# A four-layer graph network in one kernel: start-up work moved to TensorE and straight-to-place loads, an epsilon add moved to ScalarE, every engine's order and every PSUM bank laid out anew

## The chip, the cores and the metric

The kernel runs on 1 core of one Trainium2 chip. The metric is the device time of one execution, in microseconds (us), lower is better. Three runs of the kernel before are given; one more execution was profiled.

## The reference, cut to what matters

`x` is (32, 256, 256): 32 batches of 256 nodes with 256 features. `adj` is one (256, 256) matrix for all. Four layers follow each other, each with a residual and a layer norm:

```
x = layernorm(x + L0(x, adj))   # 4-head graph attention, elu, 1-head graph attention, elu, feed-forward, layernorm
x = layernorm(x + L1(x, adj))   # deg * (x Wi^T + b) + adj (x Wj^T)
x = layernorm(x + L2(x, adj))   # 8-head masked self-attention
x = layernorm(x + L3(x, adj))   # as L1, with other weights
```

The graph attention needs, per head, the logits `f1[n] + f2[m]`, with `f1 = (x W) a[:256]` and `f2 = (x W) a[256:]`. The kernel folds `W a` into two "coefficient weights" per head once, and gets f1, f2 from x by one small product. A layer norm is `(x - mean) / sqrt(var + 1e-5)`.

## The kernel before, in words

**Tiling.** A batch is 256 rows, as two tiles of 128 partitions. Most products are done to nearly full precision out of fp32r matmuls: each operand is split into a rounded upper part and the remainder (`_h` and `_l`), and `product3` issues h·h, h·l and l·h. The upper part is an ACT copy out of PSUM (`feats_copy`, `probs_t_1`, `x1t_upper`, ...), the lower part a DVE subtraction (`feats_lower`, `probs_t_lower_1`, ...) or a POOL one (`xt_lower`, `heads_lower`).

**Pipeline.** There is no scheduler. Each engine's block has an `iteration(i)`, a list of `on(i, shift, step, ...)` written out by hand, and runs it for i from 0 to 38. A step with shift s works on batch i - s, so four batches are under way at a time, and each engine issues its steps strictly in the order of its list. Waits on semaphores stand within the steps. PSUM's 8 banks are shared by a table (`BANKS`): each bank has a fixed cycle of tiles, and a step on TensorE waits till the tile before it in its bank was read (`vacant`). SP's list issues the loads of `xt` and `x` and the store of each batch.

**The chain through the norms.** `statistics` on DVE (L840, L844) gives mean and variance of a row, adds epsilon (`var_eps`, L847), POOL raises it to the power -0.5 (`inverse_root`, L338), DVE applies it (`apply_norm`, L852). There are five norms per batch. After the feed-forward (`feed_forward_2`, L1191 and L1193) come `feed_forward_sum` (L861), norm 0, `scale_gamma` (POOL, L346), `residual_1` (POOL, L351), norm 1 and then `turn_x1` on TensorE (L1094 with x). `own_and_messages_3` (L1079 with x3t) is followed by `messages_3` on DVE (L882, L883) and `aggregate_3` (L1210) on TensorE. `attention_sum` (L922) writes x3 from the attention's output, and may do so only when the store of the batch before has landed, since the last layer's result lies in the same buffer.

**Start-up.** Weights land in work buffers of the pipeline, are split into parts there, and the buffers are then used by the first batches. `setup_0` forms the coefficient weights of the 4 heads on DVE by 16 multiply-and-reduce instructions (L689), `setup_1` those of the second attention by another 16, and POOL forms `wout_l` (L300) meanwhile. `setup_2` splits the weights of layers 1 to 3 (POOL: `qkv_l`, L306). TensorE waits for all of `setup_1` ahead of `turn_1` 3 of batch 0, and for all of `setup_2` ahead of `coeff_rows_2` of batch 0 (L1171).

```
            def setup_2():
                pe.wait_ge(hi_3, 5)
                pe.wait_ge(lo_3, 3)
                pe.wait_ge(l1_lo, 1)
                pe.wait_ge(loaded_4, 16 * N_4)
                pe.wait_ge(lo_4, 1)
```

## Time and profile before

| | |
|---|---|
| median of 3 runs | 1815.33 us (1806.9, 1815.33, 1815.65) |
| profiled execution, its own time | 1811.12 us |
| its span, first to last instruction | 1809.3 us |
| PE busy / DVE / ACT / POOL | 1692.5 / 1450.2 / 1272.4 / 994.3 us |
| mean granted TensorE clock | 0.970 |
| matmuls, DVE, ACT, POOL instructions | 13440, 4787, 3405, 940 |

PE is the matmul engine, PEld its weight loads, which run beside it. "Busy" of a group sums its instructions; PE's matmuls overlap, so the distance between two starts, and not the duration of a matmul, is what one costs. Idle time is booked to the instruction that it ended with, and to what released it.

### The profile page before, as it was taken

The page shows a single profiled execution, that of the slowest core. Times are in us where ns is not written, and L with a number is a line of the kernel's source. Part 1 is how long each engine was busy: PE and PEld are TensorE (multiplying, and loading weights), DVE is VectorE, ACT ScalarE, POOL GpSimd, SP SyncE. Part 2 cuts the span into 40 slices and gives each one's busy share as a digit, 9 for nine tenths or more (in the row PEclk, how much of TensorE's full clock was granted, in tenths as well). Part 3 has the DMA queues.
Part 4 walks back from the last instruction along what each step waited for, and adds up shares of the span by engine and source line. Part 5 has one row for each costly group of instructions (what it writes and reads, how often), then busy time and mean ns, then how long its engine had stood idle before and what let it go on. Part 6 is the DMA issues. An engine that isn't in the chain of part 4 may idle for free.

```text
span 1809.3 us, 41013 instructions
## 1 busy us (share of the span) xinstructions
PE 1692.5 (94%) x13440; PEld 1482.8 (82%) x13440; DVE 1450.2 (80%) x4787; ACT 1272.4 (70%) x3405; POOL 994.3 (55%) x940
## 2 busy tenths in 40 slices
PE   3489999999999999999999999999999999999985
PEld 2478888888888888888888888888888888888863
DVE  4557888888888888888888888887888888788864
ACT  3357777777777777777767777776777777677743
POOL 1346555565655556565555666555556655555643
PEclk9699999999999999999999999999999999999998
DMA  5000000000000000000000000000000000000000
GB/s 179 12 12 13 1 19 19 19 19 19 9 11 19 19 19 19 19 14 7 19 19 19 19 19 13 7 19 19 19 19 19 7 13 18 19 19 13 13 7 12
DMA packets 33055, 35.33 MB, mean 20 GB/s; under 512 B 2256, under 2 KB 32336, under 8 KB 32848
## 3 DMA queue, kind: packets, MB, share of 16 engines
q1 hardware_dynamic: 30192, 29.11, 5.2%
q10 hardware_dynamic: 2656, 3.61, 0.6%
q8 instruction: 112, 1.84, 0.4%
q14 instruction: 95, 0.78, 0.1%
HBM read 24.32 MB, written 8.39 MB: 18 GB/s over the span
## 4 chain that ended last, share of the span: by engine, by line
PE 87%; DVE 7%; issue 2%; POOL 1%; ACT 1%; DMA 1%; ACTq 0%; DVEq 0%; POOLq 0%
PE bank L1079 49%; PE bank L1094 14%; PE bank L1256 4%; PE bank L1191 3%; PE bank L1242 3%; PE bank L1179 3%; PE bank L1267 3%; PE bank L1117 2%; PE bank L1210 2%; PE bank L1126 2%; PE bank L1193 2%; DVE p L781 1%; DVE x L852 1%; DVE elu L829 1%; DVE x L883 1%
## 5 line engine op out<-in xcount | busy, mean ns | idle before, releaser
L323 POOL TENSOR_TENSOR p<-p,inv 128x512 f32<-128x512 f32 x416 | 431.0, 1043 | 475.9 <-DVE inv L815 475.8
L474 ACT ACTIVATE p<-p,nmax 128x256 f32<-128x256 f32 x832 | 413.8, 503 | 17.3 <-DVE nmax L781 16.1
L1094 PE MATMUL bank<-ident_s,p 128*128 128x128 f32 x1664 | 257.5, 278 | 19.5 <-issue 10.0
L1094 PEld LDWEIGHTS bank<-ident_s,p 128*128 128x128 f32 x1664 | 194.3, 141 | 61.3 <-issue 23.2
L781 DVE CUSTOM_DVE_ANT_0 p<-bank,att_mask 128x256 f32<-128x256 f32 x512 | 192.3, 417 | 38.5 <-PE bank L1094 25.7
L515 ACT ACTIVATE pt<-bank 128x512 f32<-128x512 f32 x256 | 152.6, 596 | 78.8 <-PE bank L1094 78.8
L338 POOL TENSOR_TENSOR rstd<-var_eps,minus_half 128x2 f32<-128x2 f32 x160 | 111.8, 699 | 134.1 <-DVE var_eps L847 130.7
L355 POOL TENSOR_TENSOR heads_l<-elu,heads_h 128x512 fp32r<-128x512 f32 x128 | 164.8, 1299 | 32.8 <-ACT heads_h L533 32.5
L852 DVE TENSOR_SCALAR x<-x,mean_var,rstd 128x256 f32<-128x256 f32 x320 | 158.9, 536 | 3.0 <-POOL rstd L338 2.9
L474 ACT ACTIVATION_READ_ACCUMULATOR p<-p,nmax 128x1 f32 x832 | 160.7, 193 | 0.0
L1079 PE MATMUL bank<-pt_h,feats_h 128*128 128x256 f32 x512 | 153.0, 299 | 3.7 <-DVE feats_l L748 3.3
L1079 PE MATMUL bank<-wout_h,heads_h 128*128 128x258 f32 x512 | 145.9, 285 | 5.6 <-POOL heads_l L355 5.6
L470 ACT ACTIVATE p<-p 128x512 f32<-128x512 f32 x160 | 100.2, 626 | 71.1 <-DVE low L781 70.9
L1079 PE MATMUL bank<-wout_l,heads_h 128*128 128x258 f32 x512 | 145.2, 284 | 0.0
L1079 PE MATMUL bank<-wout_h,heads_l 128*128 128x258 f32 x512 | 145.0, 283 | 0.0
L1079 PE MATMUL bank<-pt_l,feats_h 128*128 128x256 f32 x512 | 144.8, 283 | 0.0
L1079 PE MATMUL bank<-pt_h,feats_l 128*128 128x256 f32 x512 | 144.7, 283 | 0.0
L781 DVE CUSTOM_DVE_ANT_0 p<-bank,gat_mask 128x256 f32<-128x256 f32 x320 | 119.8, 417 | 20.8 <-PE bank L1094 15.5
L1079 PE MATMUL bank<-wh_h,xt_h 128*128 128x512 f32 x256 | 122.3, 478 | 0.0
L840 DVE BATCH_NORM_STATS2 stats<-x 128x6 f32<-128x256 f32 x320 | 119.1, 414 | 1.8 <-POOL x L351 1.6
L815 DVE RECIPROCAL inv<-sum 128x2 f32<-128x2 f32 x416 | 65.9, 158 | 62.1 <-ACT p L474 58.7
L465 ACT ACTIVATE feats_h<-bank 128x512 fp32r<-128x512 f32 x128 | 75.8, 592 | 54.4 <-PE bank L1079 54.2
(173 smaller groups left out, 5420.5 us busy)
## 6 DMA issues: line engine op xcount, KB each, us to landing
xt_s<-in_xt_dram SPq DMA_DIRECT2D x32, 256.0 KB, 2.7
x_s<-in_x_dram SPq DMA_DIRECT2D x32, 256.0 KB, 2.9
out_dram<-x SPq DMA_DIRECT2D x32, 256.0 KB, 2.1
pt<-in_w_heads_dram SPq DMA_DIRECT2D x4, 256.0 KB, 7.2
rows<-in_row_vectors_dram ACTq DMA_DIRECT2D x1, 640.0 KB, 8.4
p<-in_a_heads_dram ACTq DMA_DIRECT2D x1, 512.0 KB, 5.3
elu<-in_a_heads_dram ACTq DMA_DIRECT2D x1, 512.0 KB, 6.5
x<-in_w_out_dram SPq DMA_DIRECT2D x2, 256.0 KB, 11.6
```

The source lines that it names most:

```text
L323: nc.gpsimd.tensor_tensor(probs, probs, spread(inv), ALU.mult).then_inc(done, 1)
L338: nc.gpsimd.tensor_tensor(rstd[:, i], var_eps[:, i], minus_half[:], ALU.pow).then_inc(rstd_ready[i], 1)
L355: nc.gpsimd.tensor_tensor(heads_l[:, 2 * h:2 * h + 2], elu1[:, h % 2], heads_h[:, 2 * h:2 * h + 2].bitcast(F32), ALU.subtract).then_inc(he ...
L465: nc.scalar.activation(feats_h[:, t, half * 512:(half + 1) * 512], banks.ap(tile)[:], ACT.Copy)\
L470: nc.scalar.activation(probs, probs, ACT.Prelu, scale=-1.0, alpha=SLOPE).then_inc(done, 1)
L474: last = nc.scalar.activation(probs[:, t], probs[:, t], ACT.Exp, bias=nmax[:, t:t + 1], scale=scale, accum_out=sums[:, t:t + 1])
L515: nc.scalar.activation(pt3[:, h % PT3], banks.half(f"t3_{h}"), ACT.Copy)\
L781: last = nc.vector.tensor_tensor_reduce(e[:, t], banks.half(tile)[:, t], mask[:, t], 1.0, 3e38, ALU.add, ALU.min, low[:, t:t + 1])
L840: last = nc.vector.bn_stats(stats[:, i, t], src[:, t])
L852: last = nc.vector.tensor_scalar(buf[:, t], buf[:, t], mean_var[:, i, t, 0:1], rstd[:, i, t:t + 1], ALU.subtract, ALU.mult)
L1079: ins = nc.tensor.matmul(out_ap, a(k), c(k), start=(n == 0), stop=(n == 3 * tiles - 1))
L1094: ins = nc.tensor.transpose(banks.half(tile)[:, k, rows_cut(t)], src[:, t, rows_cut(k)], ident[:])
```

## The change

1. **Coefficient weights on TensorE.** The host also hands in transposed W, and `a` as columns. `s_wa` and `s_wa2` form the coefficient weights by small matmuls (two moving columns each) into bank 7, and DVE copies them out (`s_wae`, `s_wa2e`). The 32 multiply-and-reduce instructions on DVE go.
2. **Loads straight to place.** Weights are loaded into the buffer of their own lower part, and split in place. No work buffer of the pipeline is borrowed except p1, elu1 and q/k for the transposed weights, so a load needs no wait. Nearly all of them are issued by SP after the first `xt` load. `xt` itself loads into the place of `xt_l`, so `load_xt` of the next batch waits for this batch's last reader on TensorE.
3. **Set-up in pieces.** `setup_0/1/2` become 15 pieces placed one by one in the lists with `once`; each user waits for its own piece, at batch 0 only. `wout_l` is made by DVE, no longer by POOL.
4. **Variance plus epsilon on ScalarE** (`variance`), an ACTIVATE with eps as bias, placed five times in ACT's list. DVE's `statistics` ends after the aggregation.
5. **All lists and BANKS are new.** The shifts go up by one for all but `xt_upper` and `xt_lower`.

The core of the diff (BANKS, lists and renamed semaphores left out but for a few lines):

```diff
+            def s_wa():
+                pe.wait_ge(loaded_turned, 16 * N_TURNED)
+                for k in range(K):
+                    for h in range(H):
+                        at = 2 * (k * H + h)
+                        for o in range(K):
+                            ins = nc.tensor.matmul(coefficient_bank[:, at:at + 2],
+                                                   turned_heads[o][:, h * D + k * P:h * D + (k + 1) * P], a_cols[:, o, h],
+                                                   start=(o == 0), stop=(o == K - 1))
+                ins.then_inc(wa_full, 1)
...
+            def variance(b, i):
+                if b == 0:
+                    act.wait_ge(pool_setup, 2)
+                act.wait_ge(mean_ready[i], b + 1)
+                nc.scalar.activation(var_eps[:, i], mean_var[:, i, :, 1], ACT.Identity, bias=eps[:, 0:1]).then_inc(var_ready[i], 1)
...
-                wait_all((stats_step[i], 2 * b + 1))
+                dve.wait_ge(stats_step[i], b + 1)
                 for t in range(T):
                     last = nc.vector.bn_aggr(mean_var[:, i, t], stats[:, i, t])
-                last.then_inc(stats_step[i], 1)
-                dve.wait_ge(stats_step[i], 2 * b + 2)
-                nc.vector.tensor_scalar(var_eps[:, i], mean_var[:, i, :, 1], EPS, None, ALU.add).then_inc(var_ready[i], 1)
+                last.then_inc(mean_ready[i], 1)
...
             def load_xt(b):
 
-                wait(sp, (xt_lo, b))
+
+                for tile in ("wh00", "wh01", "wh10", "wh11", "f"):
+                    wait(sp, banks.filled(tile, b - 1))
                 sp.dma_start(xt_s[:], rows_of(xt, b)).then_inc(xt_loaded, 16)
...
+            def s_wol(part):
+                ks = slice(part * KH // 2, (part + 1) * KH // 2)
+                lower_weights(wout_l[:, ks, 0:D], given["wout_l"][:, ks, 0:D], wout_h[:, ks, 0:D], (out_hi, part + 1), out_lo)
```

Three places of the new lists, as instructions.

TensorE, around `aggregate_3` (L1210) and `turn_x1` (L1094 with x) in a full iteration of the kernel before:

```order
L1079 MATMUL bank<-pt_h,feats_l 128x256
L1210 MATMUL bank<-mj_h,adjt_r 128x256
...
L1210 MATMUL bank<-mj_l,adjt_r 128x256
L1094 MATMUL bank<-ident_s,x 128x128 x4
L1094 MATMUL bank<-ident_s,p 128x128 x4
L1242 MATMUL bank<-k_h,q_h 128x256 x4
```

The same of the changed kernel; L1303 is `scores`, L1267 `aggregate_3`, L1143 the transposes:

```order
L1126 MATMUL bank<-pt_h,feats_l 128x256
L1143 MATMUL bank<-ident_s,x 128x128 x4
L1126 MATMUL bank<-pt_h,feats_h 128x256
...
L1143 MATMUL bank<-ident_s,p 128x128 x4
L1303 MATMUL bank<-k_h,q_h 128x256 x4
...
L1303 MATMUL bank<-k_h,q_l 128x256 x4
L1267 MATMUL bank<-mj_h,adjt_r 128x256
```

`turn_x1` now stands between `attend_1` 2 and 3, ahead of `aggregate_3`, and `aggregate_3` has moved back behind `turn_3` 1 and `scores` 1. Before, both stood one behind the other, right after `attend_1` 3.

DVE, around `attention_sum` (L957, x<-bank,x2b) in the changed kernel. The first L885 is the last norm of the batch before, whose result SP stores:

```order
L850 RECIPROCAL inv<-sum 128x2
L885 TENSOR_SCALAR x<-x,mean_var,rstd 128x256 x2
L796 TENSOR_TENSOR mj_l<-bank,mj_h 128x512
L821 SCALAR_TENSOR_TENSOR nmax<-low 128x2
L783 TENSOR_TENSOR feats_l<-bank,feats_h 128x512
L796 TENSOR_TENSOR xrt_l<-bank,xrt_h 128x512
L957 TENSOR_TENSOR x<-bank,x2b 128x512
```

Before, the norm (the first L852) stood a dozen steps ahead of `attention_sum` (L922):

```order
L852 TENSOR_SCALAR x<-x,mean_var,rstd 128x256 x2
L775 TENSOR_SCALAR g_query<-bank,select_s 2x256
...
L761 TENSOR_TENSOR xrt_l<-bank,xrt_h 128x512
L748 TENSOR_TENSOR feats_l<-bank,feats_h 128x512
L815 RECIPROCAL inv<-sum 128x2
L922 TENSOR_TENSOR x<-bank,x2b 128x512
```

Four steps now lie between a batch's last norm and the step that waits for the landing of its store.

DVE at the start of the changed kernel, up to the split of the coefficient weights (L736, L737) and the first batch (L810):

```order
L743 TENSOR_REDUCE deg<-gat_mask 128x2
...
L724 TENSOR_TENSOR wout_l<-wout_l_given,wout_h 128x4x256
L734 COPY g_query<-bank 128x8x2
L736 CAST wa_h<-g_query 128x256
L737 TENSOR_TENSOR wa_l<-g_query,wa_h 128x256
L724 TENSOR_TENSOR wh_l<-wh_l_given,wh_h 128x2x512
L810 TENSOR_SCALAR g_query<-bank,select_s 128x256
```

The masks and the first half of `wout_l` moved ahead of the coefficient weights, which take three short DVE instructions where 16 multiply-and-reduce instructions stood.

## Rows read from the trace of the kernel before

**Rows 1.** The page: its head, busy times, and the chain by engine.
```profile
span 1809.3 us, 41013 instructions
...
PE 1692.5 (94%) x13440; PEld 1482.8 (82%) x13440; DVE 1450.2 (80%) x4787; ACT 1272.4 (70%) x3405; POOL 994.3 (55%) x940
...
PE 87%; DVE 7%; issue 2%; POOL 1%; ACT 1%; DMA 1%; ACTq 0%; DVEq 0%; POOLq 0%
```
**Rows 2.** Windows: stretch and its length, then PE, PEld, DVE, ACT, POOL busy, PEclk, DMA.
```profile
0.00:50.00 50.00, 16.91 (x70) 12.51 (x70) 26.60 (x86) 17.92 (x38) 11.46 (x15) 0.95 0.49 162
50.00:100.00 50.00, 29.13 (x155) 25.37 (x155) 23.77 (x72) 20.34 (x43) 15.60 (x12) 0.71 0.04 11
...
250.00:300.00 50.00, 49.20 (x408) 43.38 (x407) 42.48 (x144) 38.37 (x105) 29.85 (x29) 1.00 0.05 17
...
1750.00:1800.00 50.00, 34.76 (x259) 26.03 (x260) 26.14 (x96) 22.39 (x67) 17.86 (x19) 0.86 0.03 11
```
**Rows 3.** One line's instructions (coeff_rows_2, twice a batch): count, durations, first and last start.
```profile
L1171 PE MATMUL bank<-ident_s,coeff x64: 269/273/417, 83.3 to 1711.5; 128*2 128x128 f32 x64
```
**Rows 4.** Windows: one full iteration, batches 12 to 15.
```profile
811.88:865.51 53.63, 52.85 (x423) 46.41 (x421) 44.53 (x148) 39.41 (x106) 30.71 (x29) 0.97 0.05 16
```
**Rows 5.** Timeline of PE in that iteration: start, us, instruction, idle before.
```profile
837.59 0.36 PE L1079 MATMUL bank<-pt_h,feats_h 128*128 128x256 f32 x1
...
844.79 0.39 PE L1079 MATMUL bank<-l_l,x3t_h 128*128 128x512 f32 x1
845.02 0.40 PE L1079 MATMUL bank<-l_h,x3t_l 128*128 128x512 f32 x1
...
848.32 0.28 PE L1079 MATMUL bank<-pt_l,feats_h 128*128 128x256 f32 x1
848.44 0.28 PE L1079 MATMUL bank<-pt_h,feats_l 128*128 128x256 f32 x1
849.00 0.36 PE L1210 MATMUL bank<-mj_h,adjt_r 128*128 128x256 f32 x1 [0.28 <-DVE x L883]
...
849.92 0.28 PE L1210 MATMUL bank<-mj_l,adjt_r 128*128 128x256 f32 x1
850.69 0.66 PE L1094 MATMUL bank<-ident_s,x 128*128 128x128 f32 x4 [0.49 <-DVE x L852]
```
**Rows 6.** Waits of the whole span: waiter <- releaser: us in total, times, longest.
```profile
PE bank L1079 <- DVE wa_l L709: 24.2, 1, 24.2
...
PE bank L1094 <- issue: 10.0, 1, 10.0
...
PE bank L1171 <- POOL qkv_l L306: 7.5, 1, 7.5
```
**Rows 7.** The chain at the start, in order of time: start, us, what.
```profile
5.75 10.44 DMA l_db<-in_l_b_dram
```
**Rows 8.** Windows: the stretch before the first matmul.
```profile
0.00:24.10 24.10, 0.00 (x0) 0.00 (x0) 10.26 (x38) 3.92 (x4) 1.57 (x6) 1.00 0.94 311
```
**Rows 9.** Timelines of POOL and DVE while `setup_1` runs.
```profile
44.28 2.69 POOL L300 TENSOR_TENSOR wout_l<-x,wout_h 128x512 fp32r<-128x512 f32 x2 [1.37 <-ACT wout_h L441]
...
44.52 1.40 DVE L689 CUSTOM_DVE_ANT_0 g_query<-x,att_t 128x256 f32<-128x256 f32 x1
```
**Rows 10.** Line L847 (var_eps): durations in ns, min/median/max.
```profile
L847 DVE TENSOR_SCALAR var_eps<-mean_var x160: 168/253/1271, 107.7 to 1805.0; 128x2 f32<-128x2 f32 x160
```
**Rows 11.** Groups by line and form: total busy, mean ns of one, idle before.
```profile
L847 DVE TENSOR_SCALAR var_eps<-mean_var 128x2 f32<-128x2 f32 x160 | 82.2, 514 | 5.5
...
L474 ACT ACTIVATION_READ_ACCUMULATOR p<-p,nmax 128x1 f32 x832 | 160.7, 193 | 0.0
...
L566 ACT ACTIVATE k_h<-bank,columns 128x256 fp32r<-128x256 f32 x64 | 26.9, 471 | 13.2 <-PE bank L1079 13.2
```
**Rows 12.** Timeline of POOL between feed_forward_2 and turn_x1, same iteration.
```profile
842.97 1.03 POOL L323 TENSOR_TENSOR p<-p,inv 128x512 f32<-128x512 f32 x1
```
**Rows 13.** DMA issues: KB each, median us to landing.
```profile
out_dram<-x SPq DMA_DIRECT2D x32, 256.0 KB, 2.1
```

More of the change, by code:

```diff
@@ L227, in on, with once @@
                 step(i - shift, *args)
-        def once(i, first, step):
+        def once(i, first, step, *args):
             if i == first:
-                step()
+                step(*args)
         def rows_of(dram, b):
@@ new lines, in _, with upper, s_wh @@
+            for o in range(K):
+                act.dma_start(turned_heads[o].rearrange("p (h n) -> p h n", n=D),
+                              w_heads_t[:, o * P:(o + 1) * P].rearrange("h p n -> p h n")).then_inc(loaded_turned, 16)
+            act.dma_start(a_cols[:], a_columns).then_inc(loaded_turned, 16)
+            def upper(dst, src, done):
+                nc.scalar.activation(dst, src, ACT.Copy).then_inc(done, 1)
+            def s_wh(part):
+                act.wait_ge(loaded_wh[part], 16 * N_WH)
+                heads = slice(part * 2 * D, (part + 1) * 2 * D)
+                upper(wh_h[:, :, heads], given["wh_l"][:, :, heads], wh_hi)
@@ L1319, in iteration @@
-                on(i, 1, feed_forward_1)
-                on(i, 0, turn_1, 1)
-                on(i, 3, own_and_messages_3, 0)
-                on(i, 1, feed_forward_2)
-                on(i, 0, attend_1, 0)
-                on(i, 2, scores, 0)
-                on(i, 0, turn_1, 2)
-                on(i, 0, project_1, 1, 1)
-                once(i, 0, setup_1)
-                on(i, 0, turn_1, 3)
-                on(i, 0, attend_1, 1)
-                on(i, 3, own_and_messages_3, 1)
-                on(i, 0, attend_1, 2)
@@ L1332, in iteration @@
[L1332 to L1342 removed]
+                on(i, 2, project_2, 1)
+                on(i, 1, coeff_rows_1)
@@ new lines, in iteration @@
+                on(i, 3, aggregate_1)
+                on(i, 4, turn_3, 5)
+                on(i, 2, coeff_rows_2)
+                on(i, 4, attend_3, 0)
+                on(i, 4, turn_3, 6)
+                on(i, 2, pairs_2)
+                on(i, 4, turn_3, 7)
+                on(i, 1, project_1, 0, 0)
+                on(i, 1, pairs_1)
+                on(i, 4, attend_3, 1)
+                on(i, 1, project_1, 0, 1)
+                once(i, 0, s_wa)
+                on(i, 3, turn_x2)
+                on(i, 2, turn_2)
@@ new lines, in iteration @@
+                on(i, 4, project_o)
+                once(i, 1, s_wa2)
+                on(i, 1, turn_1, 0)
+                on(i, 2, attend_2)
+                on(i, 3, project_qk, "q", 0)
+                on(i, 3, project_qk, "k", 1)
+                on(i, 1, turn_1, 1)
+                on(i, 2, feed_forward_1)
+                on(i, 1, project_1, 1, 0)
+                on(i, 4, turn_x3)
+                on(i, 2, feed_forward_2)
+                on(i, 1, attend_1, 0)
+                on(i, 3, scores, 0)
@@ new lines, in iteration @@
+                on(i, 1, attend_1, 1)
+                on(i, 3, project_v)
+                on(i, 1, project_1, 1, 1)
+                on(i, 1, turn_1, 2)
+                on(i, 4, own_and_messages_3, 0)
+                on(i, 1, turn_1, 3)
+                on(i, 3, turn_3, 0)
+                on(i, 4, own_and_messages_3, 1)
+                on(i, 1, attend_1, 2)
+                on(i, 2, turn_x1)
+                on(i, 1, attend_1, 3)
+                on(i, 3, turn_3, 1)
+                on(i, 3, scores, 1)
```

709 lines of the change are left out of this document (358 added, 351 removed), and 17 rows, old and new, of the table BANKS.

## The prediction

> **What bounds the kernel now.** I read the page first: PE is busy 94% of the span, and the chain that ended last runs over PE for 87% [rows 1]. The reader should see that only time in which PE stands, or starts its next matmul late, can be saved. The windows say where that is [rows 2]. From 250 us on PE is busy 49.20 of 50 us; in the first 100 us it is busy 46 us, and near the end 34.8 of 50. The idle sum is 1809.3 - 1692.5 = 116.8 us. So there are two places: start and end with most of the idle time, and a small repeated loss in the middle.
>
> The repeated loss. `coeff_rows_2` starts at 83.3 for batch 0 and near 1711.5 for batch 31 [rows 3], so 31 iterations take 1628 us, 52.5 each. In PE's timeline a 256-column matmul follows the last by 0.12 us (848.32, 848.44) and a 512-column one by 0.23 [rows 5]. Against that, `aggregate_3` starts 0.56 after its forerunner, and `turn_x1` 0.77: 0.44 + 0.65 = 1.09 us lost per iteration, both to DVE (L883, L852). The other engines have room: DVE 44.5, ACT 39.4, POOL 30.7 of 53.6 us [rows 4].
>
> The start. PE's first matmul waits 24.2 us for the coefficient weights, then TensorE waits 10.0 us (`turn_1` behind `setup_1`) and 7.5 us (`coeff_rows_2` behind `setup_2`) [rows 6].
>
> **The change part by part.** The sum is made against the profiled execution's own 1811.1 us. The median, 1815.3, is 0.23% above it.
>
> *First matmul of batch 0, -4.7 us.* Now DVE's L689 group begins when the load of l_db has landed, at 5.75 + 10.44 = 16.2 [rows 7], one of 8 small loads that all must be there. Up to 24.1 the queues move 311 GB/s, 7.5 MB [rows 8]. In the changed kernel `coeff_rows_1` needs wa_l, and DVE makes it behind the first half of `wout_l`, which waits for the loads of W_out and its transpose. ACT's 1.5 MB and SP's first 3.1 MB are 4.6 MB, at 311 GB/s 14.8 us, with a first landing some 1 us late 16. Then ACT's xt and wout copies (1.5), DVE's subtraction (1.2) and three short ones (0.8) give 19.5. The 32 matmuls of `s_wa` (16 in the code; a float32 one runs as two) lie before that, while the loads come in. Bounds: 0 if the loads share the queues worse, -7 if W_out lands with the rest of the heads' weights.
>
> *The two holds, -17.5 us.* `setup_1`: POOL's four wout_l and DVE's 16 coefficient instructions ran together, and those took 1.40 us beside a POOL instruction [rows 9]. Both leave: `s_wa2` is TensorE's, and two DVE subtractions replace POOL's. `setup_2` becomes pieces behind their loads. All of 10.0 + 7.5 goes.
>
> *What comes back, +5 us.* The same copies and subtractions still run, now between steps of batches 0 and 1: ACT's l3, adj and l1 (2.7), DVE's second wout half (1.2), `s_wa2` on PE (32 x 0.12 = 3.8 at the spacing of [rows 5], twice that at the lower clock), and POOL's three qkv parts (3.9) ahead of `inverse_root` 2 of batch 0. The first batch is bound by its chain and not by PE, so a part hides: I take 5 of 11.6, bounds 2 and 11.
>
> *Variance on ScalarE.* On DVE a var_eps takes 168 ns at best, 514 in the mean, 1271 at worst [rows 10, 11]. In the timeline the long ones are those under which POOL computes. Five a batch are 2.6 us of DVE's 44.5 that go. What one costs on ACT no row shows: below, the 193 ns of the accumulator read (128x1), above, the 471 of a bias copy of 256 columns [rows 11]. I take 0.2, nearest in size, so 1 us a batch on ACT (2.4 at the upper end) with 14 us free. It costs the chain nothing while ACT is free, up to an exp pair (1 us) if ACT is in one. The Trainium skill (SBUF - State Buffer, "SBUF: two separate sides") says that DVE and GpSimd share a port pair by an exclusive lock held for the whole instruction. By that rule the whole difference from 168 goes away for good, as I have it. The same skill (VectorE: DVE Perf Modes, on the TRN2 errata) gives ScalarE a fixed 224 cycles for any SBUF source, an estimate of 0.19 us each; it speaks against moving so small an operation, but by it the sum stays the same.
>
> *The two places in the middle, -34 us.* 1.09 x 31. `aggregate_3` used to start 849.00 - 843.86 = 5.1 us after the second `own_and_messages_3` began (its last matmul is at 845.02 [rows 5], five spacings earlier 843.86), held by 0.44. Now there lie between: that step (1.4), two `attend_1` (24 x 0.12 = 2.9), two transposes (0.9), `scores` (0.9): 6.1, enough for the 4.7 that it needs. `turn_x1` started 13.1 us after `feed_forward_2` ended (837.59 to 850.69 [rows 5]). Of these the chain loses 1.03 to a probs_3 that POOL ran between gamma and residual [rows 12], now placed behind them, and about 0.7 to a slow var_eps. It then needs 11.4. PE's work in between is now three `attend_1` (4.3), `scores` (0.9), `project_v` (1.4), three 512-column steps (4.2), three transposes (1.1): 12.0. Both losses should go.
>
> *New waits in the middle, +12 us.* TensorE's list is shorter in front of `turn_x3` and `attend_1` 0, and DVE's is full there: from x4's norm, over the landing of its store (2.1 us [rows 13]), to `attention_sum`, norm 3, k and q parts and `feats_lower`. Adding durations along it I get between 0 and 0.9 us late; I take 0.4 per iteration. Bounds: 0 and 2.5.
>
> *One more row-tiled group standing alone* (`pairs_2` between two transposes), +3 us: about 0.1 per iteration.
>
> *End, 0 (-4 to +4).* The last batches are bound by the chain, which has the same steps.
>
> Sum: -4.7 - 17.5 + 5 - 34 + 12 + 3 = -36.2, so 1811.1 - 36 = 1775, and with the median's 0.23%, **1779 us**.
>
> **The rivals.**
> *Nothing new waits*, and the first batches hide more: -4.7 - 17.5 + 3 - 34 + 3 = -50, 1765 as a median. For it: DVE and ACT have 9 and 14 us free. Against: single waits here are missed by tenths.
> *Only the start pays.* The middle finds other waits worth the old 1.09: -17 + 3 = -14, 1801. For it: the shared order is packed as tightly as before, and any of some 45 steps may be late.
> *The start is bound by its loads.* SP issues 25 loads alone and ACT meets `s_l3`, the last to land, ahead of `probs_t_1` 0. Half of the start's 17 us stay: 1787.
> *DVE overruns (slower).* The mechanism: `attention_sum` is now four steps (2.3 us) behind the norm whose store it waits for, and DVE stands behind it. PE took 22.1 us from `attend_3` 1 to `attend_1` 0 (the latter at 837.59 [rows 5]); without `project_v`, `own_and_messages_3`, one `project_1` and a stretch at the lower clock the new list leaves 16. DVE has 24 of its 73 steps there, an even share of 44.5 - 2.6 us [rows 4] being 13.8, so it decides once its holds (store, exp, POOL) pass 2.2 us. With 4.5 us held, TensorE loses 2.3, net 1.2 above before: -17 + 37 + 3 = +23, 1838. The Trainium skill (DMA: Bandwidth & Descriptors, "Anatomy of one DMA") puts about 2 us of fixed cost on a transfer, nearly all of it completion; the store's 2.1 agrees, so it cannot shrink.
>
> **How the numbers follow.** Forecast 0.50, nothing new waits 0.16, only the start pays 0.16, loads bind 0.11, DVE overruns 0.07. 0.5% of the median is 9 us, about what a measurement of this kernel can tell from no change. Faster by more (below 1806) are the first two, the loads case and most of "only the start": 0.86. The same: 0.08, slower 0.06. The range reaches from the second case with its bounds (1752) to beyond "only the start" (1810); the overrun and some of both tails are outside.
>
> **What would show it.** Right: first matmul of batch 0's coefficients near 19.5; no PE wait over 5 us after it; `coeff_rows_2` of batch 0 near 64 instead of 83; 31 iterations of about 51.9 (52.5 now); no PE idle before `aggregate_3` and `turn_x1`; ACT's variance near 0.2 us. Wrong: `coeff_rows_2` spacing at 52.5 or above with PE waiting for DVE before `turn_x3`, `attend_1` or `attend_2`; `attention_sum` idle for the store by over 1 us; a long wait behind loads at 20 to 35 us.

## The result, and the profile after

| | before | after |
|---|---|---|
| median of the runs | 1813.4 us (4 runs, 1806.9 to 1815.7) | 1742.9 us (4 runs, 1741.3 to 1752.0) |
| profiled execution, its own time | 1811.12 us | 1741.75 us |
| its span | 1809.3 us | 1740.0 us |
| mean granted TensorE clock | 0.970 | 0.988 |

The ratio is 0.9627, 95% interval 0.9584 to 0.967: 70 us faster, where 36 were forecast and 63 was the most that the range allowed. In the page of the changed kernel, against [rows 1], PE's busy time fell by 16 us although it has 64 matmul records more, DVE's by 96, and ACT's rose by 32:

```profile
span 1740.0 us, 41150 instructions
...
PE 1676.8 (96%) x13504; PEld 1470.2 (84%) x13504; DVE 1354.3 (78%) x4566; ACT 1304.3 (75%) x3563; POOL 990.8 (57%) x937
...
PE 94%; issue 1%; DVE 1%; POOL 1%; ACT 1%; DMA 1%; ACTq 0%; POOLq 0%; DVEq 0%
```

PE's busy time can fall without a matmul less: a matmul takes longer at the lower level of the clock. The windows of the changed kernel (columns as in [rows 2]) show PE busy in the whole of the middle, where 49.20 of 50 us stood, and in 29 and 41 us of the first two stretches, where it was 17 and 29:

```profile
0.00:50.00 50.00, 29.39 (x174) 25.97 (x174) 20.91 (x52) 25.49 (x49) 11.80 (x16) 0.97 0.55 183
50.00:100.00 50.00, 41.16 (x228) 34.23 (x228) 24.96 (x73) 25.73 (x59) 16.15 (x15) 0.83 0.04 11
```
```profile
250.00:300.00 50.00, 50.00 (x412) 43.97 (x410) 40.69 (x140) 39.35 (x110) 30.19 (x29) 1.00 0.05 17
```

The marks that the prediction named. `coeff_rows_2` (L1226 now, against [rows 3]) begins at 58.7 for batch 0, with 64 forecast, and near 1645.1 for batch 31. The list of PE's waits over the whole span begins with the loads of the coefficient columns; none stands in the middle, between 150 and 1640 us. The epsilon add takes ACT 0.29 us, with 0.2 forecast. And `attention_sum` (L957) stands for the landing of the store by 12.7 us in 29 of 32 batches, 0.44 each, without a wait of PE behind it. Waits, then the two lines:

```profile
PE bank L1106 <- DMA a_cols<-in_a_columns_dram: 12.1, 1, 12.1
PE bank L1126 <- DVE pt_l L796: 6.8, 3, 3.9
PE bank L1143 <- POOL p L336: 6.2, 6, 1.9
PE bank L1143 <- DVE x L885: 5.4, 3, 3.7
PE bank L1126 <- POOL heads_l L370: 5.3, 2, 4.6
```
```profile
L1226 PE MATMUL bank<-ident_s,coeff x64: 269/273/273, 58.7 to 1645.2; 128*2 128x128 f32 x64
L470 ACT ACTIVATE var_eps<-mean_var,eps x160: 283/293/298, 84.0 to 1735.5; 128x2 f32<-128x2 f32 x160
L957 DVE TENSOR_TENSOR x<-bank,x2b x32: 681/692/693, 171.2 to 1720.5; 128x512 f32<-128x512 f32 x32
...
  DMA out_dram<-x: 12.7, 29
```

The chain of the changed kernel at the start, in order of time (start, us, what), shows the first coefficient matmul at 20.12 (19.5 forecast, 24.17 before), but not through `wout_l`, which the forecast took for its bound: `a_cols` lands at 12.03, `s_wa` runs 7.0 us, and three DVE instructions follow.

```profile
2.85 9.18 DMA a_cols<-in_a_columns_dram
12.03 0.04 issue
12.08 7.00 PE bank L1106 x32
19.08 0.02 issue
19.10 0.19 DVE g_query L734
...
19.64 0.44 DVE wa_l L737
20.07 0.04 issue
20.12 3.73 PE bank L1126 x12
```

**Where the 69.3 us between the two spans lie.** From the starts of `coeff_rows_2` one gets the length of each iteration:

```
interval between coeff_rows_2 of successive batches, us
before  46.2 49.6 | 52.0 53.7 52.1 53.7 52.1 53.6 52.1 53.7 52.1 52.1 53.7 52.1 53.6 ...
after   49.4 50.7 | 51.2 51.3 51.3 51.3 51.3 51.3 51.3 51.3 51.3 51.3 51.3 51.3 51.3 ...
```

Up to batch 2's `coeff_rows_2`: 179.1 before, 158.8 after, **-20.3** (of the 24.6 at batch 0, two longer intervals give 4.3 back). The 29 intervals behind it: 1532.3 before, 1486.3 after, -46.0. That is two things. The short interval went from 52.07 to 51.28, 29 x 0.79 = **-22.9** (and 0.7 in the last one). And 14 of the intervals before were longer by 1.6, which none is now: **-22.4**. From the last `coeff_rows_2` to the end: 97.8 before, 94.9 after, **-3.0**. The sum is -69.3. The alternation of 52.07 and 53.65 was there to be read in the trace of before, and the prediction divided 1628 by 31 and saw 52.5.

What is different in a long interval? The records of the granted clock have 14 stretches of 3.41 us at 0.5, the lower level (1.2 GHz), between 150 and 1700 us, 105.8 apart and once 157: 236.0, 341.8, 447.6, ... 1662.8. The changed kernel has none between 118 and 1712 us. Windows of the kernel before, the time just ahead of such a stretch and the stretch itself:

```profile
812.90:816.30 3.40, 3.40 (x41) 2.12 (x39) 3.37 (x13) 1.27 (x3) 0.00 (x0) 0.99 0.47 159
816.30:819.72 3.42, 3.42 (x17) 2.57 (x10) 1.78 (x9) 2.36 (x7) 1.04 (x1) 0.51 0.00 0
```

PE was busy through both. PE's timeline of before there shows what it did: `turn_3` 7, `pairs_2`, `pairs_1` and `attend_3` 1, all in small matmuls, and then `turn_x2` and `project_1` at half pace (0.63 us for a matmul that takes 0.39 elsewhere). `pairs_1` and `pairs_2` use 2 rows of the array at a time, `attend_3` 32 of its 128 columns; such matmuls, which take a part of the array each, are called tiled here:

```profile
812.81 0.60 PE L1094 MATMUL bank<-ident_s,p 128*128 128x128 f32 x4
813.34 1.12 PE L1126 MATMUL bank<-g_key,g_query 2*128 2x256 f32 x4
814.44 1.15 PE L1117 MATMUL bank<-g_key,g_query 2*128 2x256 f32 x16
815.52 1.27 PE L1256 MATMUL bank<-pt,v_s 128*32 128x256 f32 x16
816.72 1.12 PE L1094 MATMUL bank<-ident_s,x 128*128 128x128 f32 x4
...
818.06 0.63 PE L1079 MATMUL bank<-wh_l,xt_h 128*128 128x512 f32 x1
```

In the changed kernel `project_1`(0, 0), six full matmuls of 512 columns, stands between `pairs_2` and `pairs_1`. The two waits of [rows 5] are also gone. Either could be why the clock now holds.

### The profile page after: what moved, and what is told of

It is laid out like the page before. It is cut to its first block, busy times and chain, and to the rows that moved or that the text cites. A ratio compares the mean times of both kernels' runs of the same rounds, so it can differ in the third digit from the quotient of the medians.

```text
span 1740.0 us, 41150 instructions
## 1 busy us (share of the span) xinstructions
PE 1676.8 (96%) x13504; PEld 1470.2 (84%) x13504; DVE 1354.3 (78%) x4566; ACT 1304.3 (75%) x3563; POOL 990.8 (57%) x937
## 3 DMA queue, kind: packets, MB, share of 16 engines
HBM read 25.12 MB, written 8.39 MB: 19 GB/s over the span
## 4 chain that ended last, share of the span: by engine, by line
PE 94%; issue 1%; DVE 1%; POOL 1%; ACT 1%; DMA 1%; ACTq 0%; POOLq 0%; DVEq 0%
PE bank L1126 54%; PE bank L1143 13%; PE bank L1267 4%; PE bank L1317 4%; PE bank L1248 3%; PE bank L1303 3%; PE bank L1330 3%; PE bank L1236 3%; PE bank L1169 2%; PE bank L1178 2%; PE bank L1250 2%; DMA a_cols<-in_a_columns_dram 1%; PE bank L1106 0%; PE bank L1226 0%; POOL p L336 0%
## 5 line engine op out<-in xcount | busy, mean ns | idle before, releaser
L1143 PE MATMUL bank<-ident_s,p 128*128 128x128 f32 x1664 | 245.0, 276 | 6.5 <-POOL p L336 6.2
L1143 PEld LDWEIGHTS bank<-ident_s,p 128*128 128x128 f32 x1664 | 192.8, 142 | 45.2 <-issue 24.5
L534 ACT ACTIVATE pt<-bank 128x512 f32<-128x512 f32 x256 | 152.4, 596 | 91.6 <-PE bank L1143 89.6
L885 DVE TENSOR_SCALAR x<-x,mean_var,rstd 128x256 f32<-128x256 f32 x320 | 138.8, 476 | 14.7 <-POOL rstd L351 14.2
L1126 PE MATMUL bank<-wh_h,xt_h 128*128 128x512 f32 x256 | 114.9, 449 | 0.0
L1126 PEld LDWEIGHTS bank<-pt_h,feats_h 128*128 128x128 f32 x512 | 97.8, 191 | 14.8 <-issue 9.3
L470 ACT ACTIVATE var_eps<-mean_var,eps 128x2 f32<-128x2 f32 x160 | 46.7, 292 | 81.9 <-DVE mean_var L879 81.9
```

The lines of the kernel that those rows point to most:

```text
L534: nc.scalar.activation(pt3[:, h % PT3], banks.half(f"t3_{h}"), ACT.Copy)\
L885: last = nc.vector.tensor_scalar(buf[:, t], buf[:, t], mean_var[:, i, t, 0:1], rstd[:, i, t:t + 1], ALU.subtract, ALU.mult)
L1126: ins = nc.tensor.matmul(out_ap, a(k), c(k), start=(n == 0), stop=(n == 3 * tiles - 1))
L1143: ins = nc.tensor.transpose(banks.half(tile)[:, k, rows_cut(t)], src[:, t, rows_cut(k)], ident[:])
```

## The experiments

**What brought the clock down: a run of small matmuls, or the waits?** Four kernels, in TensorE's list alone.

```diff
  before, e1:            |   before, e2:
   on(i, 1, pairs_2)
+  on(i, 0, project_1, 0, 0)
   on(i, 0, pairs_1)
-                        |  + on(i, 0, project_1, 0, 0)   (e2: here, not above)
   on(i, 3, attend_3, 1)
   on(i, 2, turn_x2)
-  on(i, 0, project_1, 0, 0)
```

> The kernel before with one line of TensorE's list moved: project_1(0, 0) now stands between pairs_2 and pairs_1, which followed each other. Question: in the kernel before every second iteration from 150 to 1700 us has a stretch of 3.4 us at a granted clock of 0.5 (236.0, 341.8, 447.6 ... 1662.8, each starting inside attend_3 1, right behind turn_3 7, pairs_2 and pairs_1), and its iteration is 53.65 us where the other one is 52.07; the changed kernel has no such stretch from 118 to 1712 us. Theory A (the run of row-tiled small matmuls pairs_2, pairs_1, attend_3 1 brings the clock down, and the change parted it): the stretches vanish, all iterations are about 52.1, and the time falls by 14 x 1.6 = 22 to 25 us, to about 1789. Theory B (TensorE's two waits, 0.44 us before aggregate_3 and 0.65 us before turn_x1, bring it down): the waits are still there, so the stretches stay, and the time stays within 3 us of 1813.

Measured: ratio to before 0.9976 (0.9966 to 0.9987), 1810.1 us. The stretches are gone: none between 140 and 1737 us, and all intervals from the fourth on are 52.57. That settles the question of the clock for these two theories: one step moved, both waits still there (29 and 30 times, as the waits of this run between 150 and 1700 us show), no stretch. The time was expected 20 us lower, and that part failed: in the profiled executions (spans 1809.3 and 1808.9) the short interval is 0.5 us longer, which gives back 15 of the 22, and the first two intervals 7 more.

```profile
PE bank L1094 <- DVE x L852: 16.6, 30, 1.8
PE bank L1210 <- DVE x L883: 8.5, 29, 0.3
```

Of the 0.5, 0.4 can be placed: `project_1` starts 0.30 us behind the last matmul of `pairs_2`, where it started 0.03 behind that of `turn_x2`, and `attend_2` waits 0.13 more. A change between tiled and full matmuls costs, and the split adds one. (The Trainium skill, TensorEngine Tiling (Array Packing), "Key Properties", says that changing the tiling mode drains TensorE; the trace agrees that such a change costs time, 0.27 us for the way out.)

> The kernel before with project_1(0, 0) moved to between pairs_1 and attend_3 1: pairs_2 and pairs_1 still follow each other, but attend_3 1 stands behind a 1.4 us run of 512-column matmuls. Theory A as in the run before: the run is parted here too, so the stretches vanish or become rarer; if it is the two pairs steps alone that matter, they stay. Theory B: stretches stay, the time within 3 us of 1813.

Measured: 1.0127 (1.0107 to 1.0147), 1837.5 us. The stretches did not go, they became more: 21 between 180 and 1700 us. So parting the run somewhere is not enough; `pairs_2` and `pairs_1` side by side still do it, and in more iterations than before. (The short intervals are 52.6, as in e1, and 20 of the last 29 are long: the two together are the 22 us.) Theory A's milder reading, that the two pairs steps matter, is what is left of it.

The changed kernel, joined (e3) and with a wait put in (e4):

```diff
  e3:                            e4:
   on(i, 2, pairs_2)             +  on(i, 2, turn_x1)
   on(i, 4, turn_3, 7)              on(i, 1, attend_1, 2)
-  on(i, 1, project_1, 0, 0)     -  on(i, 2, turn_x1)
   on(i, 1, pairs_1)
   on(i, 4, attend_3, 1)
+  on(i, 1, project_1, 0, 0)
```

> The changed kernel with project_1(0, 0) moved from between pairs_2 and pairs_1 to behind attend_3 1, so that pairs_2, turn_3 7, pairs_1 and attend_3 1 follow each other as in the kernel before. Theory A: the stretches at 0.5 come back about every second iteration, and the time rises by 15 to 25 us to 1758 to 1768. Theory B: there are still no waits of TensorE before aggregate_3 and turn_x1, so none come back and the time stays at 1743, apart from up to 3 us of reordering.

Measured: 1.0092 (1.0059 to 1.0124) of before, 1828.6 us: the move of one step takes back all that the change had won, and more. There are 18 stretches at 0.5 between 200 and 1700 us, of 3.4 or 6.8 us, and intervals of 52.7 to 55.8 from the fourth on. It is more than was expected, since even the short intervals are 1.4 longer. Of the 82 us between the two spans 41 are that, 34 are the long intervals, and 6 came up to batch 2. In the short ones `pairs_1`, six matmuls earlier now, waits for ACT's pt (L534), and another wait follows, as its waits from 150 to 1640 us show:

```profile
PE bank L1169 <- ACT pt L534: 20.5, 28, 0.7
PE bank L1126 <- DVE mj_l L796: 5.8, 20, 0.3
```

> The changed kernel with turn_x1 moved one step ahead, before attend_1 2 (12 matmuls, 1.4 us), so that TensorE waits there for x1 in each iteration. By the forecast's own figures the chain has 0.6 us of slack, so a wait of about 0.8 us comes in every iteration. Theory A: no stretches at 0.5 come back, and the time rises by the wait alone, 31 x 0.8 = 25 us at most, 1743 to 1768. Theory B: the stretches at 0.5 come back with the wait, for another 20 to 25 us, and the iterations alternate by 1.6 us again. The alternation, not the sum, tells the two apart.

Measured: 0.9714 (0.9684 to 0.9745), 1762.1 us. `turn_x1` starts 0.62 us after its forerunner instead of 0.12, in each iteration, and no stretch at 0.5 comes back from 155 to 1674 us; all intervals are 51.7. The wait costs itself, not the clock. The profiled execution (1766.8) is 25 us longer than the changed kernel's: 29 x 0.45 = 13 in the intervals, and most of the rest at the start, where `coeff_rows_2` of batch 0 is 9 us later, for a reason that was not looked for. Theory B is out from both sides. Windows from 400 to 1400 us of before, e1, e3, e4 and the changed kernel; the eighth number is the granted clock:

```profile
400.00:1400.00 1000.00, 984.67 (x7965) 867.92 (x7964) 843.37 (x2787) 744.39 (x2005) 581.88 (x550) 0.98 0.06 16
```
```profile
400.00:1400.00 1000.00, 984.68 (x8008) 859.33 (x8004) 843.89 (x2796) 745.82 (x2014) 583.75 (x551) 1.00 0.05 16
```
```profile
400.00:1400.00 1000.00, 982.59 (x7811) 857.76 (x7809) 782.33 (x2643) 751.60 (x2069) 576.80 (x543) 0.97 0.05 16
```
```profile
400.00:1400.00 1000.00, 995.46 (x8134) 872.09 (x8133) 811.50 (x2750) 782.66 (x2148) 598.12 (x564) 1.00 0.05 17
```
```profile
400.00:1400.00 1000.00, 1000.00 (x8201) 881.00 (x8200) 814.12 (x2765) 785.19 (x2161) 600.50 (x566) 1.00 0.05 17
```

PE is busy for the same 984.7 us in the first two, and only one of them has the full clock.

**Epsilon on ScalarE.** The part alone, in the kernel before (e5: `variance` as in the change, placed behind `exp_3` 7, `keys`, `elu_relu_1` 0, `exp_3` 2 and `mj1_upper` 0), and undone in the changed kernel (e6).

```diff
-                last.then_inc(stats_step[i], 1)
-                dve.wait_ge(stats_step[i], 2 * b + 2)
-                nc.vector.tensor_scalar(var_eps[:, i], mean_var[:, i, :, 1], EPS, None, ALU.add).then_inc(var_ready[i], 1)
+                last.then_inc(mean_ready[i], 1)
```

> The kernel before with part 4 of the change alone: epsilon is added by ScalarE in five steps placed in ACT's list, DVE's statistics ends after the aggregation. Forecast's view (the add is off the path and takes about 0.2 to 0.3 us on ACT; the changed kernel's mean is 292 ns): DVE's busy time falls by about 5 x 0.5 x 32 = 80 us less what the add's removal frees of nothing, ACT's rises by 47, and the two waits of TensorE before aggregate_3 and turn_x1 shrink by at most the excess of a slow add, 0.35 us each where POOL was in the way: 0 to 11 us faster, 1802 to 1813. Rival (ACT is in an exp or a copy when the mean comes, so each norm's chain grows by 0.3 to 1 us and TensorE, which already waits for x1, waits as much longer): 31 x 0.3 to 0.7 = 9 to 22 us slower, 1822 to 1835. The stretches at 0.5 stay in either case (Theory A of the earlier runs).

Measured: 0.9996 (0.9987 to 1.0005), 1812.4 us, no difference. PE's wait before `aggregate_3` is gone (0.56 us to the standard 0.12), but `turn_x1`, the next step, starts 0.19 us later behind it, and `feed_forward_1` 0.25. The interval stays at 52.1.

> The changed kernel with part 4 undone: DVE adds epsilon again, ACT's five steps are gone. If the part is worth something in the new order, as the forecast's 2.6 us of DVE time per batch says, DVE falls behind at its fullest place and the time rises by 5 to 30 us (attention_sum, norm 3, TensorE before turn_x3 or attend_1). Rival (DVE has 9 us of 51 free, so the add is hidden there as well): within 3 us of 1743. No stretch at 0.5 in the middle either way.

Measured: 0.9664 (0.9647 to 0.9681) of before against 0.9627 for the change; 1751.4 us against 1742.9. In the profiles the interval is 51.50 against 51.28, and the second one 54.4 against 50.7: some 6 + 3.7 us. `feed_forward_1` begins 0.24 us behind its forerunner where it was 0.11. So the part is worth 8 us or so, in the new lists and not in the old. The 95% interval overlaps that of the change's first four runs (0.9584 to 0.967), but not that of its second measurement (e15, 0.9594 to 0.9634), and the intervals between batches tell the two apart.

**The two waits without the clock.** e5, with two steps swapped: on POOL `residual_1` ahead of `probs_3` 0, on DVE `messages_3` 1 ahead of `elu_1` 1.

```diff
+                on(i, 1, residual_1)
                 on(i, 2, probs_3, 0)
-                on(i, 1, residual_1)
```

> The kernel before with ScalarE's epsilon, and with POOL's residual_1 ahead of probs_3 0 and DVE's messages_3 1 ahead of elu_1 1, so that both of TensorE's waits in the middle shrink or go, while pairs_2, pairs_1 and attend_3 1 still follow each other. Forecast's term for the middle: 1.09 us per iteration, up to 34 us, so 1780 to 1800. By Theory A (the row of small matmuls) the stretches at 0.5 stay and iterations still alternate by 1.6 us; by Theory B (the waits) the stretches go with the waits and the time falls by a further 24, to 1757 to 1775.

Measured: 0.9986 (0.9976 to 0.9997), 1812.0 us. The edit failed to remove the wait: the one before `aggregate_3` is gone, the one before `turn_x1` grew by 0.15 us, from 0.78 to 0.93 after its forerunner, and the stretches stay. Its waits:

```profile
PE bank L1105 <- DVE x L863: 20.3, 30, 1.4
```

In both runs what TensorE gained at `aggregate_3` it lost at `turn_x1`: x1 comes when its chain has run, and TensorE reaches it earlier only to stand. The two waits were not 1.09 us to be had one by one. What removed both in the changed kernel shows in the times from the start of `feed_forward_2`'s last matmul (837.56 before, 847.88 after, in the iterations of these lines), means of 19 iterations without a stretch at 0.5:

| us after that start | before | e7 | after |
|---|---|---|---|
| `residual_1` ends (POOL) | 7.70 | 6.83 | 6.83 |
| `statistics` 1 begins (DVE) | 8.06 | 8.07 | 7.36 |
| its mean and variance are ready | 9.08 | 9.09 | 8.39 |
| epsilon is added | 9.98 | 9.89 | 9.33 |
| norm 1 begins (DVE) | 11.90 | 10.99 | 10.60 |
| norm 1 ends | 13.07 | 12.70 | 11.34 |
| `turn_x1` begins (TensorE) | 13.13 | 12.75 | 12.43 |

DVE's two instruction groups in these iterations, before and after:

```profile
845.62 0.74 DVE L840 BATCH_NORM_STATS2 stats<-x 128x6 f32<-128x256 f32 x2
849.46 1.17 DVE L852 TENSOR_SCALAR x<-x,mean_var,rstd 128x256 f32<-128x256 f32 x2
```
```profile
855.24 0.74 DVE L875 BATCH_NORM_STATS2 stats<-x 128x6 f32<-128x256 f32 x2
858.50 0.73 DVE L885 TENSOR_SCALAR x<-x,mean_var,rstd 128x256 f32<-128x256 f32 x2
```

The chain is 1.7 us shorter after, and TensorE's work up to `turn_x1` 0.4 longer (12.03 without its waits, 12.43 now). With the work alone, 0.6 us of wait would be left. Little of the shorter chain is what e7 gave: there `residual_1` ended 0.87 sooner, and DVE came to `statistics` 1 no earlier, since it had other steps of its list ahead of it. Nor is it the epsilon, which comes 0.9 us behind the variance in either kernel: ACT takes 0.29 for it, but is busy when it could start. It is DVE's new order, by which `statistics` 1 begins 0.7 sooner and norm 1 stands less behind other steps, and norm 1 itself, 0.74 us instead of 1.17.

**The start.** e8 gives TensorE's hold for `setup_2` to the first users of each piece. e12 also leaves the 16 coefficient instructions of `setup_1` out, e13 is e8 with DVE's `setup_2` behind `coefficients_2`, e14 is both.

```diff
-                once(i, 1, setup_2)                     # TensorE
+                if b == 0:                              # own_and_messages_1
+                    pe.wait_ge(l1_lo, 1)
...
-                for k in range(KH):                     # DVE, e12 and e14
-                    coefficient_weights(stage_wout[k // K][:, k % K], k, [stage_ao[:, i] for i in range(2)], wa2)
+                step(nc.vector.memset(wa2[:], 0.0))
...
-                once(i, 0, setup_2)                     # DVE, e13 and e14
                 on(i, 0, feats2_lower, 1)
                 on(i, 3, norm_4)
                 on(i, 0, coefficients_2)
+                once(i, 0, setup_2)
```

> The kernel before with TensorE's hold for all of setup_2 (7.5 us ahead of coeff_rows_2 of batch 0) taken out and each of its waits given to the first step that needs that piece: own_and_messages_1, aggregate_1, project_qk, project_v, project_o, own_and_messages_3, at batch 0 only. Forecast's view (the hold is a wait on the path, its cost is its length): coeff_rows_2 of batch 0 comes 7 us sooner, the end as well, 1806. Rival (the pieces are late for the very next users, so TensorE stands at own_and_messages_1 or project_qk instead): the interval to batch 1's coeff_rows_2 grows by what was saved, and the time stays within 2 us of 1813.

Measured: 1.0002 (0.9993 to 1.0011). The 7.5 us hold is gone and nothing is won: TensorE waits 6.8 us for DVE at the same place, and `coeff_rows_2` begins at 82.2 instead of 83.3. DVE's timeline in this run shows why. It stood in `setup_2` between the two halves of `feats2_lower` (L755), for copies that ACT made one after another:

```profile
75.85 0.42 DVE L755 TENSOR_TENSOR feats_l<-bank,feats_h 128x256 fp32r<-128x256 f32 x1
76.99 1.23 DVE L737 TENSOR_TENSOR l_l<-pt,l_h 128x1024 fp32r<-128x1024 f32 x1 [0.73 <-ACT l_h L446]
80.01 1.64 DVE L739 TENSOR_TENSOR l_l<-p,l_h 128x1024 fp32r<-128x1024 f32 x1 [1.79 <-ACT l_h L451]
81.58 0.15 DVE L754 COPY coeff<-bank 128x2 f32<-128x2 f32 x1
81.64 0.41 DVE L755 TENSOR_TENSOR feats_l<-bank,feats_h 128x256 fp32r<-128x256 f32 x1
```

> The kernel before with TensorE's hold for setup_2 given to the users, as in an earlier run, and with DVE's 16 coefficient instructions of setup_1 left out: wa2 is set to zero instead, so the logits of the second graph attention are not computed from their weights. In that earlier run TensorE, freed of the 7.5 us hold, waited 6.8 us for DVE's feats_lower ahead of coeff_rows_2 instead, and nothing was won. Theory C (the gain at the start came from DVE's work of some 14 us, that stood ahead of batch 0's steps in its list, and the two holds only showed it): coeff_rows_2 of batch 0 comes 10 to 15 us sooner, at 68 to 73, and the time falls by 8 to 13 us, to 1801 to 1806. Rival, Theory D (POOL's four wout_l of 2.7 us each and the loads hold it as much): under 4 us.

Measured: 0.9983 (0.9972 to 0.9995), 1808.0 us; `coeff_rows_2` at 77.9. Between the two theories: the hold at `turn_1` 3 shrinks from 11.5 us (in e8; 10.0 before) to 4.3, the wait of 6.8 stays.

> The kernel before with setup_2's hold given to the users, as in the earlier run, and DVE's setup_2 moved behind coefficients_2 in DVE's list. In that earlier run DVE stood in setup_2 from 76.3 to 81.6 us (two subtractions, and its waits for ScalarE's seven set-up copies) between the two halves of feats2_lower, which TensorE's coeff_rows_2 of batch 0 waits for. Theory E (the start's wait was neither the hold nor the coefficient work but set-up steps standing in the first batch's chain on the engine that feeds TensorE): coeff_rows_2 of batch 0 comes at 76 to 77 where it was 82.2, and the end 3 to 5 us sooner than in that run, 1809 to 1811. Rival (the ACT copies and the next users hold it as much): coeff_rows_2 sooner, but the next interval longer by the same.

Measured: 0.9982 (0.9969 to 0.9996), 1810.1 us. `coeff_rows_2` at 77.7, 4.5 us sooner than in e8, as Theory E says; the next interval is 51.6 instead of 49.6 and takes 2 of it back, as the rival does.

> The same, and the 16 coefficient instructions of setup_1 on DVE left out as well (wa2 is zero, so the second attention's logits are not computed from their weights). Theory E with C: coeff_rows_2 of batch 0 at 72 to 73, and the end 5 to 8 us below the kernel before, 1804 to 1806. If nearly all of the changed kernel's 18 us at the start came from the set-up's place in the lists, this kernel has the most of it that the old lists allow; if it stays within 3 us of before, the gain needs what only the new lists have (batch 1's first steps beside batch 0's chain).

Measured: 0.9963 (0.9949 to 0.9976), 1807.0 us. `coeff_rows_2` at 72.3, as expected: 11 us less than before. At batch 1's it is 6.0 ahead of before (123.5 against 129.5), at batch 3's 4.4, at the end 3.2 (by the medians 7, since the profiled execution of the kernel before is one of its shorter ones). The old lists give most of a gain in batch 0 back, in the iterations right behind it.

**More to be had.** e9 puts `a_cols` and the transposed weights first in ACT's load queue and `s_wae` ahead of `s_wol` 0 on DVE; e10 moves `turn_3` 6 ahead of `attend_3` 0, which puts two tiled groups side by side; e11 has both. e15 is the changed kernel and e16 e11 again, on one chip.

```diff
+            act.dma_start(a_cols[:], a_columns).then_inc(loaded_turned, 16)      # e9, ahead of the other loads
...
+                on(i, 4, turn_3, 6)      # e10
                 on(i, 4, attend_3, 0)
-                on(i, 4, turn_3, 6)
                 on(i, 2, pairs_2)
```

> The changed kernel with ScalarE's load queue in another order (a_cols and the two transposed head weights ahead of the second half of wh) and DVE's s_wae ahead of s_wol 0. In the changed kernel TensorE's s_wa began at 12.08 us, when a_cols had landed (9.2 us after its issue, the fifth of its queue), ended at 18.9, and coeff_rows_1 of batch 0 began at 20.12. Forecast's view (the start is a chain of loads, then s_wa, then two DVE copies, and the pipeline behind it moves with it): s_wa begins near 9, coeff_rows_1 near 17, and the end comes 2 to 3.5 us sooner, 1739.5 to 1741. Rival (DVE's and ACT's steps behind it are the bound of the first batch, and the second half of wh lands later now): coeff_rows_1 comes sooner but coeff_rows_2 of batch 0 stays at 58.7 and the time within 1 us of 1743, or is above it.

Measured: 0.964 (0.9624 to 0.9656), 1744.9 us. The first coefficient matmul is at 17.07, 3.05 sooner; 1.4 of it is left at batch 0's `coeff_rows_2`, 2.0 at the last one (1643.1), and nothing at the end: from there it takes 100.5 us, with 94.9 in the changed kernel.

> The changed kernel with turn_3 6 moved ahead of attend_3 0, so that attend_3 0 and pairs_2 follow each other as one run of row-tiled matmuls, 2 us long, and one way in and one way out of such a run are saved. By the pitches of the changed kernel's rows (0.31 us at the end of attend_3 0 against 0.03 to 0.12 between other steps, 0.20 ahead of pairs_2) the saving is 0.3 to 0.4 us per iteration: 9 to 12 us, 1731 to 1734. Theory A, that a longer run of such small matmuls brings the clock down: the stretches at 0.5 come back in the middle, 1.6 us or more at a time, and if they come every second iteration the time rises by 12 to 15 us net, to 1755 to 1758.

Measured: 0.9625 (0.9606 to 0.9644), 1741.9 us. The interval fell by 0.15 (51.13), half of what was expected: `turn_3` 6 follows its forerunner 0.20 closer, `pairs_2` 0.11 farther; 4.6 us in all, of which 3.2 were lost at the start and the rest near the end. No stretch at 0.5 came back between 122 and 1671 us: these two groups side by side do not bring the clock down.

> Both edits of the two runs before together. If the two are independent, the changes add: 2 to 3.5 us off for the start, and what the adjacency brings in each iteration (9 to 12 us less, or 12 to 15 more if the clock falls again). It is a candidate for a kernel faster than both, at 1728 to 1732 if both views hold.

Measured: 0.9628 (0.9613 to 0.9644), 1742.1 us. 6.3 us ahead at the last `coeff_rows_2` (1638.8), then 101.6 us to the end.

> The changed kernel itself, unedited, on the chip of the run below and with a second profile. Its four times so far lie from 1741.3 to 1752.0. If the stretches at 0.5 in its last 70 us are not the same in each execution, this profile has them elsewhere than 1712.7, 1723.0 and 1736.6, and its distance from the last coeff_rows_2 to the end is not 94.9 but up to 6 us more, as in the run with the coefficient loads first (100.5); if they are the kernel's own, both are the same again.

Measured: 0.9614 (0.9594 to 0.9634), 1741.8 us; 94.2 us at the end, and the stretches at 1723.7 and 1733.9. They are not at the same places as in the first profile, but the end takes as long.

> The changed kernel with both edits (coefficient loads first, turn_3 6 ahead of attend_3 0) a second time, beside the changed kernel on the same chip. By its intervals it is 6 us ahead when the last coeff_rows_2 begins (1638.8 against 1645.1). If its long stretch at 0.5 near the end (1707.8 to 1731.7) was that execution's own, the end comes near 1736; if it belongs to the kernel, the 6 us are given back again and the times of the two overlap, 1740 to 1744.

Measured: 0.9596 (0.9577 to 0.9616), 1740.0 us. It has its long stretch again, from 1707.4 to 1731.3, and again 101.5 us to the end. Windows of this run: up to the stretch, and the stretch, in which PE ran 64 matmuls in 16.3 busy us:

```profile
1638.40:1707.40 69.00, 53.94 (x448) 43.04 (x445) 47.57 (x171) 39.64 (x119) 32.62 (x33) 0.98 0.03 9
1707.40:1731.30 23.90, 16.29 (x64) 9.75 (x64) 4.84 (x13) 4.48 (x12) 4.06 (x5) 0.50 0.04 12
```

Two of its four executions took 1738 and two 1742, with mean clocks of 0.985 or more and of 0.982. TensorE's waits in this last part have the same releasers and lengths as in the changed kernel (3.7 us for norm results, 1.4 for `x3t_l`), but full matmuls follow each other by 0.43 us in the stretch. So the clock of the last batches, where TensorE has little left to do, can take back a gain of 2 to 6 us; why it is low for so long in these kernels is not shown. The intervals of e9 to e11 are shorter, but none of the times is outside the scatter of the changed kernel, and no version is claimed that beats it.

## Why the prediction was right and wrong

**The direction was right, the size was half.** The sum had -36.2; the span moved by -69.3. The 33 between them: 22.4 of slow stretches, 3.1 at the start (-20.3 against -17.2, up to batch 2), 4.6 in the short intervals (-23.6 against -19), 3.0 at the end.

*The step that failed* is "The repeated loss", and with it a term that the sum puts at nothing: what TensorE's lower clock costs in the middle. The prediction made one mean out of 31 iterations, 52.5 us, and read PE's timeline in one of them. The 14 stretches at 0.5, 1.6 us each, stood in the same records; the first window that it quotes from the middle lies between two of them and says 1.00 [rows 2], and the iteration that it took for its timeline was a long one, with 0.97 [rows 4]. It even names "a stretch at the lower clock" in the overrun rival, and leaves it out of the new list's time there without asking what made it or what its going is worth. Its term for the tiled group standing alone, +3, counted the parting of `pairs_2` and `pairs_1` as a cost alone. e1 shows that parting them ends the stretches, and e3 that joining them again brings them back: -22.4 us where the sum has 0. With that term the sum would have been -58.6.

*The two places in the middle* (-34) and *new waits* (+12), *tiled group* (+3): the net was -19, and the short intervals gave -23.6. Both waits went, 1.02 us by the distances of the two steps to their forerunners. New waits: none on TensorE, 0 where 0.4 per iteration was taken; DVE does wait for the store, 0.44 us, and has the time. The group alone costs 0.29 us per iteration at its two borders (0.20 and 0.31, where one transpose follows another by 0.11) and not 0.1, so 9 us and not 3. The errors offset each other in part: 12 too much for new waits, 6 too little for the group. The forecast had the chain at 11.4 us and TensorE's work in between at 12.0 (its five terms add up to 11.9); they are 11.34 and 12.43. The size was right and the reasons not: `probs_3` behind `residual_1` (its 1.03) gave nothing by itself (e7), the epsilon nothing at this place (its 0.7), and what shortened the chain was DVE's order, of which the prediction says nothing. That part of it was luck.

*The first matmul*, -4.7: -4.05, right in size by luck and wrong in reason. Not `wout_l` but the landing of `a_cols` and 7.0 us of `s_wa` bound it; the forecast had placed `s_wa` out of the way, under the loads. e9 moved it by another 3.05.

*The two holds*, -17.5, and *what comes back*, +5: at batch 0's `coeff_rows_2` the whole start gave -24.6 (-17.2 forecast), at batch 2's -20.3. But e8 shows that the hold of 7.5 was no cost of its own: behind it stood DVE in its set-up steps, and with hold, set-up steps and coefficient work all out of the way the old lists have 4.4 us left of it at batch 3. The distance from `project_1` (1, 1) to `turn_1` 3 of batch 0 shows how far each got: 12.7 us before, 6.9 in e14, 1.8 after. What the new lists, the pieces and the loads straight to place each gave beyond e14's share is not separated.

*Variance*: 0.29 us on ACT, where 0.2 was taken and 0.19 estimated beside it. The sum gave the part no term, and it is worth about 8 us in the new lists (e6), none in the old (e5).

*The end*, 0: -3.0, within its bounds.

Of the rivals, "nothing new waits" came nearest: its sum of -50 is 19 us short of -69.3. It lacks the 22.4 of the stretches and 4 at start and end, and has 7 too much in the middle. DVE's overrun, the slower case, had its cause in place, the 0.44 us at `attention_sum`, and not its price.

## What to carry to other kernels

Look at the intervals of a pipelined kernel one by one before dividing by their number: a period of two is invisible in the mean, and an unbroken "busy" row hides it as well. Where a granted clock below 1 stands beside a busy PE, look at which matmuls ran just ahead; moving one group of full matmuls between two groups of small ones took 22 us of slow stretches away here. In the old order the move lost nearly all of it again at its own borders and at the start, in the new one it did not, and the same move one step later made it worse, so it is to be tried and read, not assumed. A long hold in the list of waits is a price only if what stands behind it is ready.

## What the runs showed of the hardware

In the kernel before the granted clock fell to 0.5 fourteen times in the middle while PE was busy; it had stood for 0.15 us at most just ahead of any of these falls. Each time PE had just run the two-row matmuls of `pairs_2` and `pairs_1` and most or all of `attend_3` 1. `attend_3` 0 with `pairs_2` side by side, 2 us long, leaves the clock at 1.00 (e10), and `pairs_2` with `pairs_1` does not even when `attend_3` 1 is parted from them (e2). What in these matmuls decides it is not shown.

At the very start the windows say 1.00, but the trace's first record of the clock stands at 23.1 us in the changed kernel, so the 1.00 ahead of it is no record. The pace there is the lower one: `s_wa`'s pairs follow each other by 0.43 us, those of `s_wa2` at 26.5 us by 0.22, and a 512-column matmul by 0.43 until 22.8 us and by 0.23 from 23.2 on. PE's timeline of the changed kernel:

```profile
21.99 0.63 PE L1126 MATMUL bank<-wh_l,xt_h 128*128 128x512 f32 x1
22.42 0.63 PE L1126 MATMUL bank<-wh_h,xt_l 128*128 128x512 f32 x1
22.84 0.53 PE L1126 MATMUL bank<-wh_h,xt_h 128*128 128x512 f32 x1
23.22 0.39 PE L1126 MATMUL bank<-wh_l,xt_h 128*128 128x512 f32 x1
23.45 0.40 PE L1126 MATMUL bank<-wh_h,xt_l 128*128 128x512 f32 x1
```

So `s_wa` cost 7.0 us where the same work at 26 us took 3.5.
